# Attention kernel: the seven loads of unit u+2 issued as one group instead of three

## The diff under test

SyncE issues all six loads of `m_q` and `m_k` and the load of `a_vs` for unit u+2 behind one pair of waits: two steps of unit u multiplied, and the adding DMA of kt = 6 in the second half of unit u-1 landed. The waits for the first and the second adding DMA of unit u's first half are gone from SyncE's program. `dma_added(u, h, kt)` is the count that says that the adding DMA of tile kt in half h of unit u has landed.

```diff
                     if exists(u + 2):
                         sp.wait_ge(pv_done, ESTEPS * u + LOAD_AFTER)
                         sp.wait_ge(acc_ended, dma_added(u - 1, 1, 6))
-                        mx.load(sp, u + 2, (r + 2) % RING, qk_hi, qk_lo, (0, 1, 2, 3))
-                        sp.wait_ge(acc_ended, dma_added(u, 0, 3))
-                        mx.load(sp, u + 2, (r + 2) % RING, qk_hi, qk_lo, (4, 5))
+                        mx.load(sp, u + 2, (r + 2) % RING, qk_hi, qk_lo)
+                        load_v(u + 2, (r + 2) % RING)
                     store_sums(u - 1, 1)
                     spread_sums(u - 1)
                 store_outputs(u, 0)
                 if exists(u - 1):
                     store_reciprocals(u - 1)
-                    if exists(u + 2):
-                        sp.wait_ge(acc_ended, dma_added(u, 0, 6))
-                        load_v(u + 2, (r + 2) % RING)
                 if exists(u + 1):
                     mx.place_rows(sp, u + 1, (r + 1) % RING)
```

## What the kernel has to compute

```python
x = L0_attn_hidden_state                      # (4, 1024, 512)
# attention on _layernorm(x):
q = _split_head(hidden_state @ Wq.T + bq)     # 16 heads of 32
k = _split_head(hidden_state @ Wk.T + bk)
v = _split_head(hidden_state @ Wv.T + bv)
scores = jnp.einsum('bhqd,bhkd->bhqk', q, k) * scale
probs = jax.nn.softmax(scores, axis=-1)
out = jnp.einsum('bhqk,bhkd->bhqd', probs, v)
# ...
x = x + _layernorm(attention(_layernorm(x)))
x = x + _layernorm(ffn(_layernorm(x)))
```

## The kernel as it stood

| what | before |
|---|---|
| time, median of 3 runs | 1446.53 us (1443.48 to 1451.23) |
| profiled execution: own time, span | 1434.49 us, 1432.7 us |
| TensorE (PE) busy | 1383.9 us, 97% of the span |
| GpSimd (POOL) busy | 951.2 us, 66%; 9 tenths or more in all slices of the attention loop but its first three |
| ScalarE (ACT), VectorE (DVE) busy | 796.3 us (56%), 994.0 us (69%) |
| largest idle time of PE between 420 and 1080 us, by releaser | 1.3 us in total, behind `m_q<-m_c_lo` |
| idle time of ACT in front of exponentials between 420 and 1080 us, behind PE | 127.6 us in total, 168 times |
| adding DMA `a_acc_p<-a_probs`, issue to landing, 420 to 1080 us | 6.9 / 8.9 / 12.9 us (least, median, most), 51 issues |
| load `m_k<-qk_hi`, 512 KB, median issue to landing | 10.2 us |
| load `a_vs<-v_d`, 512 KB, median issue to landing, 560 to 650 us | 3.2 us |
| data moved, 560 to 650 us, in 40 slices | mostly 200 to 250 GB/s where DMA is busiest |

### Its profile

One profiled execution on the slowest core, in us unless ns is written; L12 is line 12 of the kernel. 1 busy time (PEld: TensorE's weight loads), 2 busy tenths in 40 slices (PEclk: granted clock), 3 DMA queues, 4 the chain that ended last, 5 costly groups with the idle time before them and its releaser, 6 DMA issues.

```text
span 1432.7 us, 23731 instructions
## 1 busy us (share of the span) xinstructions
PE 1383.9 (97%) x7088; PEld 867.3 (61%) x7088; DVE 994.0 (69%) x1598; ACT 796.3 (56%) x1444; POOL 951.2 (66%) x440
## 2 busy tenths in 40 slices
PE   6999999989999999999999999999999999999995
PEld 5887888864455544545445545554454368888884
DVE  5444334677777777777777777777775978888783
ACT  5323222115677776777677767777677744444442
POOL 0000000005899999999999999999999158888873
PEclk9999999999999999999999999999999999999998
DMA  7477544638477768768768767776876125444431
GB/s 285 156 193 269 178 176 148 185 139 186 96 174 166 162 150 184 166 148 185 158 150 179 169 153 176 167 159 152 185 191 143 40 80 137 122 130 131 122 101 38
DMA packets 124967, 222.95 MB, mean 156 GB/s; under 512 B 16196, under 2 KB 67012, under 8 KB 117188
## 3 DMA queue, kind: packets, MB, share of 16 engines
q1 hardware_dynamic: 116232, 158.79, 39.3%
q0 software_dynamic: 8640, 62.92, 21.6%
HBM read 98.92 MB, written 59.24 MB: 110 GB/s over the span
## 4 chain that ended last, share of the span: by engine, by line
PE 68%; DMA 3%; DVE 3%; issue 1%; ACT 1%; POOL 1%; SPq 0%; POOLq 0%; DVEq 0%; ACTq 0%
PE a_s L1127 18%; PE a_o L1139 17%; PE m_pm L612 15%; PE a_s L77 9%; PE a_o L77 4%; PE m_pm L77 3%; PE a_s L1163 2%; DMA m_q<-m_c_lo 1%; DVE a_acc_p L1079 1%; PE m_pm L1652 1%; DVE m_nmax L627 1%; DMA a_acc_p<-a_probs 1%; PE m_pm L1127 1%; DMA den_d<-a_den 1%; ACT a_probs L1030 0%
## 5 line engine op out<-in xcount | busy, mean ns | idle before, releaser
L627 DVE TENSOR_REDUCE m_nmax<-m_pm 128x1 f32<-128x1024 f32 x512 | 602.7, 1218 | 187.9 <-PE m_pm L612 185.8
L1030 ACT ACTIVATE a_probs<-a_s 128x512 f32<-128x512 f32 x960 | 525.1, 598 | 200.0 <-PE a_s L1127 179.8
L1127 PE MATMUL a_s<-m_q,m_k 98*128 98x512 f32 x960 | 369.2, 425 | 6.6 <-DVE a_ones L1113 4.3
L1127 PEld LDWEIGHTS a_s<-m_q,m_k 98*128 98x128 f32 x960 | 181.0, 189 | 244.2 <-ACT a_probs L1030 176.3
L612 PE MATMUL m_pm<-m_k,m_q 96*128 96x512 f32 x1024 | 325.4, 400 | 3.4 <-DVE m_nmax L627 3.4
L945 POOL TENSOR_TENSOR a_acc_b<-a_acc_b,a_probs 128x2048 f32<-128x2048 f32 x60 | 283.2, 4721 | 3.2 <-ACT a_probs L1030 0.5
L1139 PE MATMUL a_o<-a_probs,a_vs 128*32 128x512 f32 x2048 | 277.2, 608 | 3.6 <-ACT a_probs L1030 2.7
L612 PEld LDWEIGHTS m_pm<-m_k,m_q 96*128 96x128 f32 x1024 | 191.4, 190 | 44.9 <-DVE m_nmax L627 8.0
L945 POOL TENSOR_TENSOR a_acc_p<-a_probs 128x2048 f32<-128x2048 f32 x30 | 139.3, 4644 | 109.7 <-ACT a_probs L1030 109.7
L241 POOL TENSOR_TENSOR q_rstd<-q_veps,q_mhalf 128x4 f32<-128x4 f32 x8 | 8.1, 1013 | 227.9 <-DVE q_veps L316 227.9
L945 POOL TENSOR_TENSOR a_acc_b<-a_probs 128x2048 f32<-128x2048 f32 x30 | 147.2, 4907 | 3.4 <-ACT a_probs L1030 3.4
(11 more groups left out here) (139 smaller groups left out, 1965.1 us busy)
## 6 DMA issues: line engine op xcount, KB each, us to landing
a_acc_p<-a_probs POOLq DMA_DIRECT2D x60, 1024.0 KB, 8.5
qk_hi<-q_o_hi SPq DMA_DIRECT2D x64, 256.0 KB, 2.4
qk_lo<-q_o_lo SPq DMA_DIRECT2D x64, 256.0 KB, 2.5
m_q<-qk_hi SPq DMA_DIRECT2D x32, 512.0 KB, 6.6
m_k<-qk_hi SPq DMA_DIRECT2D x32, 512.0 KB, 10.2
v_d<-q_o_v SPq DMA_DIRECT2D x32, 256.0 KB, 2.3
m_q<-qk_lo SPq DMA_DIRECT2D x16, 512.0 KB, 8.7
m_k<-qk_lo SPq DMA_DIRECT2D x16, 512.0 KB, 5.4
```

Source lines behind the costliest of these rows:

```text
L627: self.nc.vector.tensor_reduce(self.nmax[:, r, m:m + 1], self.pm[:, m % 2], AX.X, ALU.max, negate=True).then_inc(self.taken[m % 2], 1)
L1030: nc.scalar.activation(probs[:, (ESTEPS * r + s) % SLOTS, h], score_bank(u, s, h), ACT.Exp, scale=SCALE).then_inc(s_taken, 1)
L1127: nc.tensor.matmul(score_bank(u, s, h), mx.k[r][0:STACK, h, kt * P:(kt + 1) * P], mx.q[r][0:STACK, h, half * QH:(half + 1) * QH], start=Tr ...
```

## Measured

New time over old: 1.0207, so slower.

The changed kernel took 1470.35, 1474.08 and 1474.39 us; the kernel before, in runs on the same chip, 1445.01 us (median of 4). The ratio is 1.0207, with a 95% interval of 1.0173 to 1.0241: slower by some 2%. A fourth run of 1689.3 us at a granted clock of 0.753 was disturbed and is left out of the comparison.

What follows compares the result with a forecast made beforehand. TensorE sets the end, with GpSimd nearly full. GpSimd's new wait, net 2.3 us less 0.9 us slack, leaves about 1.4 us a unit, some 18 us over 13 units, halved to 9 us: 1455 us, range 1441 to 1480 us.

Steps and rivals of the forecast that it cites:

- the mechanism and the side: Attention loop: first adding DMA lands late behind the grouped loads, GpSimd waits before the second; slower by over 0.5%, chance 0.48.
- the join's wait: GpSimd's wait for adding DMAs at the join, 1 us in a unit, goes because the second is clear of loads.
- the size of the wait: First adding DMA lands after 12 to 15 us, say 13.5; GpSimd waits about 3.3 us before the second issue.
- the slack: GpSimd's slack behind exponentials takes 0.9 us in a unit of the net 2.3 us, leaving about 1.4 us.
- the buffers: Six buffers still hide a part of the delay, so about half of some 18 us over 13 units remains: 9 us.

## Review

### Why the prediction was right in direction and wrong in size

**The main cause.** Issued in one group, the loads for a later unit are still moving when the first adding DMA of a unit starts. It lands 14.5 us after its issue on the average; before, 9.8 us. GpSimd issues the second adding DMA only behind that landing, so the distance between the two issues grew from 10.59 us to 15.11 us, and GpSimd, whose own work fills almost the whole unit, became the engine that sets the pace: 54.42 us for a unit in place of 51.76 us, 34.6 us over thirteen units in the two profiled executions. With the same issues but half of the bytes in each load, GpSimd's waits for adding DMAs were gone, the distance fell back to 10.37 us and six units to about 51.0 us; the kernel took 1454.46 us, with 21 us lost in three units in which TensorE paused at the loop's turn (where the program branches back, every third unit). With the second adding DMA sent to an accumulator of its own, so that GpSimd needn't wait for the first, nine of thirteen units took 51.0 to 53.2 us although the first still landed only after 14.4 us; the kernel took 1461.21 us, with the same pauses in three of the other four. So the units without a pause show the cause, and the two whole times, 1.0075 and 1.0122 of the kernel before where the change has 1.0207, show only a part of the loss coming back.

**Right: the mechanism and the side.** The prediction had the first adding DMA land late, GpSimd wait for it before the second, and the join's wait go. All three happened between 420 and 1080 us: 56.9 us of waits in front of the second adding DMA where 2.7 us had been, and 12.8 us of waits at the join gone. The forecast of 9 us more was far below the 29 us that the medians show, for two reasons told below; that the range of 1441 to 1480 us held the 1474 us is due to its width.

**Wrong: the size of the wait.** The prediction priced two loads beside an adding DMA at 4 us, and took 13.5 us, the middle of 12 to 15, for the landing with three more loads in the way, and 3.3 us for GpSimd's wait. The landing took 14.5 us on the average, inside those bounds but 1.0 us above the middle, and the second issue came 0.6 us behind it, which the prediction put at nothing. So the wait was 4.7 us. The two key loads alone account for nearly all of it: with the load of the values put back and six loads left in the group the landing took 14.4 us and the distance between the two issues was 14.93 us, 4.3 us above before. The values, last in the queue, added 0.2 us.

**Right: the slack.** From that wait the prediction took off 1 us for GpSimd's wait at the join and 0.9 us for its waits for exponentials, which would go. The distance from the second to the third issue of an adding DMA in a unit fell by 1.70 us and that from the fourth to the next unit's first by 0.42 us; that from the third to the fourth grew by 0.28 us, which leaves 1.84 us.

**Wrong: the buffers.** What remained, 1.4 us in a unit and 18 us in all, was then halved to 9 us, as the six buffers of exponentials were to hide a part. They hide nothing of it here. A buffer takes up a delay once; an engine that is late by the same amount in every unit uses it up and then sets the pace. The trace shows GpSimd doing so: units 1 and 7 of the changed kernel took 53.84 and 53.83 us by GpSimd's issues, ScalarE did not wait for an adding DMA in them at all, and in unit 7 GpSimd had no idle time but one wait of 4.79 us for the landing. With the measured terms the sum is 4.52 us less 1.84 us, 2.7 us in a unit, about 35 us in the profiled pair; with the predicted terms and without the halving it would have been 18 us.

**Not the cause: ScalarE's wait.** In the changed kernel ScalarE waits 33.9 us for landings of adding DMAs, and TensorE stands still behind it, which looks like the whole loss. With a buffer of its own for the step that meets the late landing first, the kernel still took 1471.11 us, ratio 1.0194, and GpSimd's unit 54.26 us. ScalarE's waits did not all go with this, 28.5 us stayed at later buffers; but with GpSimd's wait taken away and ScalarE's program left alone, they fell to 10.8 us.

On the DMA engines the Trainium skill, "DMA: Bandwidth & Descriptors", section "Issuing engines are not separate DMA queues", says that DMAs started by different engines run on the same 16 DMA engines and interleave. This case's traces agree: with two more loads of 512 KB issued by SyncE ahead of it, GpSimd's first adding DMA landed after 14.4 us in place of 9.8 us.

**Left open.** Why a pause at the loop's turn shows in two of the experiments, and not in the changed kernel to that extent, was not tried. Nor was what makes four of the changed kernel's units longer than the other nine (55.1 to 56.4 us against 53.4 to 53.9 us). In three of the four TensorE stood still for 3.2 to 3.9 us, in the fourth for 2.0 us, and had a granted clock near 0.5 behind it, so some of their 9 us may be TensorE's.

### What to carry to other kernels

When two engines are both nearly full, work out the cycle of each by itself, its own work and its own waits, and compare: in this kernel a wait that recurred in every unit went, beyond the slack, into the period of the engine that had no more of it, and the buffers between the engines didn't reduce it. Transfers that are needed much later should be issued where no transfer with a waiting engine is about to start; what counted here is which loads were still ahead of the urgent one or beside it, and not only how many were issued. When a forecast has a price for part of the traffic, apply it to what stands ahead of the urgent transfer, and little to what stands last: here two key loads cost 4.3 us, and one load behind them 0.2 us.

### What the runs showed of the hardware

**TensorE's clock after a stall.** In unit 6 of the kernel after, between 681 and 693 us, stretches of 2 us read as follows (us, busy us of each engine, granted clock, DMA share, GB/s):

```profile
core 0: us, PE busy (x) PEld busy (x) DVE busy (x) ACT busy (x) POOL busy (x), PEclk, DMA share, GB/s
681.00:683.00 2.00, 0.84 (x3) 0.37 (x3) 1.30 (x2) 0.00 (x0) 0.00 (x0) 1.00 0.94 256
683.00:685.00 2.00, 0.00 (x0) 0.00 (x0) 0.11 (x1) 0.58 (x2) 0.11 (x1) 0.84 0.70 219
685.00:687.00 2.00, 1.93 (x4) 1.45 (x5) 0.00 (x0) 1.99 (x5) 2.00 (x2) 0.50 0.46 93
687.00:689.00 2.00, 2.00 (x10) 0.20 (x8) 1.22 (x1) 0.60 (x1) 2.00 (x1) 0.50 1.17 233
689.00:691.00 2.00, 2.00 (x8) 1.28 (x5) 0.00 (x0) 0.60 (x1) 2.00 (x2) 0.50 1.03 208
691.00:693.00 2.00, 2.00 (x14) 0.93 (x12) 1.88 (x2) 1.55 (x3) 2.00 (x1) 0.96 0.37 132
```

TensorE stood still for 3.23 us before 685.07 us. The granted clock then was 0.50, 1.2 GHz, until about 691 us, and full again, 2.4 GHz, after it. The Trainium skill, "TensorE: Matmul & The Clock Gate", Part 1, has these two levels, the lower one for an idle engine; the rows agree. So TensorE's stall was followed by about 6 us at half its speed. That alone need not lengthen a unit whose pace GpSimd sets: unit 8 of the same kernel has a mean granted clock of 0.94, as this one has, and took 53.77 us, no more than the units at 1.00.

**A pause at the loop's turn.** With half of the bytes in each load, TensorE paused for 4.18, 4.46 and 4.18 us at the three turns of the loop; with the separate accumulator for the second adding DMA for 3.70, 3.63 and 3.63 us; in the changed kernel for no more than 0.88 us there, and before for no more than 0.59 us. With half of the bytes, the granted clock behind the first of these pauses was 0.50 from 543 to 551 us. A unit with a pause took 57.4 to 58.5 us against 51.0 us. The Trainium skill, "Runtime: NRT & Kernel Launch", section "Instruction fetch mechanics", says that a taken branch to code outside the fetched pages makes the engine wait for a DMA to fetch it. The pauses stand at the branch and name no other releaser, which fits. So does a row of the traces: a DMA queue of the kind that they call `instruction` (q8) moves a packet in each of the six pauses, and TensorE goes on 2.0 to 2.5 us behind it. There the packet comes 5.6 to 6.8 us behind GpSimd's issue of the unit's last adding DMA; at the same turns of the kernels before and after it comes within 1.4 us of that issue. Whose instructions the packet holds the traces don't say. That the fetch was late because it stood behind the adding DMA is a guess that no run here tried.
